# A two-layer decoder with selective scans: preparation operands in PSUM, and VectorE's preparation step behind each slot's scan

## The chip, the core and the metric

One core of a Trainium2 chip runs the whole program in one launch. The engines are named as in the profile: PE is TensorE, DVE is VectorE, ACT is ScalarE, POOL is GpSimd and SP is SyncE, whose queue issues the loads. The metric is the device time of one execution in microseconds (us).

## The reference

A residual stream `x` (16 sequences of 64 tokens, 128 channels: 1024 tokens) passes six sublayers, each followed by a layer norm: selective scan, gated experts, routed experts, four selective-scan blocks with an output projection, attention, and routed experts again. The change concerns the selective scans. One block computes:

```python
xz = xn @ W_in.T
xc, z = jnp.split(xz, 2, axis=-1)            # 256 channels each
xc = silu(causal_depthwise_conv(xc) + conv_b)
dt, B, C = jnp.split(xc @ Wx, [64, 80], axis=-1)
delta = softplus(dt @ Wdt + bdt)
A = -jnp.exp(A_log)                          # 256 x 16
h = jnp.exp(delta_t * A) * h + (delta_t * xc_t) * B_t     # over the tokens, 16 states
y = sum over the 16 states of h * C_t
y = (y + xc * D) * silu(z)
out = y @ W_out.T + x
```

Five such blocks run: one in the first layer, four in the second. Everything is float32, with 128 channels on partitions and tokens along the free axis.

## The kernel before

**Stages and slots.** The 1024 tokens are two halves of 512. A stage is one block on one half, so five blocks make ten stages, 0 to 9. Stages 0 and 1 are the first layer's block, 2 to 9 the second layer's four. Stages 3 to 8 are three turns of a loop that every engine runs (two stages a turn). Between stages 1 and 2 stand the gated and the routed experts, after stage 9 attention and the second routed experts. A stage has 16 slots, one for each state index n.

**What a slot does.** PE spreads row n of B and of C over the partitions (`spread_b`, `spread_c`, L416 and L420) into PSUM. DVE multiplies by B (`mul_b`, L1095, one instruction for each 128 channels, PSUM result) and runs the recurrence (`scan_n`, L1102, two instructions). ACT makes the decays `exp(delta*A)` three slots ahead (`decay`, L827, two instructions) and copies the spread C to SBUF (`copy_c`, L833). POOL multiplies the states by C (`mul_c`, L1391, 128x1024, both inputs in SBUF). PE sums the products over n with an identity matmul (`ysum`, L433), two slots or more behind.

There is one PSUM bank for the spread B. So `spread_b` of slot n+1 waits until both `mul_b` of slot n are done, and DVE has the time of the scan in between to cover it.

**The preparation of the next stage** is woven into the 16 slots of the present one, by tables of slot numbers (`PE_AT`, `ACT_AT`, `VEC_AT`, `POOL_AT`, and `YSUM_AT` for which sums PE does in which slot). In order: `square`, `ms` and `rstd` (the norm), `xn` (DVE, L1064), `conv` of two channel groups (PE, L388, four taps each), `conv_copy` (ACT, L774), `silu` (ACT, `u` of both groups at L779 and L781, then `z` at L784), `z` (PE, L394), `xproj` (PE, L400), `split_bc` (ACT, L789 and L790: the dt rows and the leading bf16 part of B and C), `bc_res` (DVE, L1068), `bc_mid` (ACT, L794), `bc_lo` (DVE, L1072), `dt` (PE, L409), `softplus_in` (ACT, L801 to L803: three instructions for each group, of which the third makes a mask), `softplus` (exp and log, L809 and L811), `series` (ACT, L815), `delta_sum` (POOL, L1385), `small` (DVE, L1076, both inputs in SBUF), and `delta` (DVE, in slot 15: a predicated copy, L1084, and the product `du`, L1086, both inputs in SBUF).

Stage 0's preparation runs alone at the start (`prep_alone`), stage 2's beside the routed experts (tables `PE_BESIDE`, `ACT_BESIDE`, `VEC_BESIDE`). Stages 1 and 9 prepare nothing: stage 1 makes the expert gates instead (masks on DVE, L1122), stage 9 keys and values for the attention. The stage before is finished in the first slots: its last two sums, then `gated` (DVE, slot 2, L1110), `skip` (PE, which overwrites the sums' bank and so waits for `gated`, L428), `out_proj` (PE, L443) and `resid` (DVE, slot 4, L1117).

**Order.** Each engine runs its instructions in the order in which its block of the program writes them, and waits on semaphores. In a slot DVE writes `mul_b`, then what `VEC_AT` names, then `scan_n`. ACT writes `copy_c` of the next slot, then what `ACT_AT` names, then `decay` of slot n+3. WK[0] and WK[1] are the two PSUM banks in which all matmuls of the preparation land.

ACT looks functions up in a table that an ACT_TABLE_LOAD instruction brings in. The kernel asks for the set with log and exp by itself (`log_exp_tables`); where an instruction needs a function that the present set lacks, the compiler puts a load ahead of it.

## Time and profile before

| | |
|---|---|
| three runs | 1182.17, 1182.89, 1185.06 us; median 1182.89 |
| the profiled execution | 1183.61 us, its span 1181.8 us |
| busy over the span | PE 963.0 us (81%), DVE 804.3 (68%), ACT 615.1 (52%), POOL 426.0 (36%) |
| chain that ended last | PE 57%, DVE 23%, issue 12%, ACT 5% |

The profiled execution took 0.72 us more than the median. The shares mix the scan stages with the expert and attention parts, in which DVE has little to do; from 554 to 625 us, one loop stage, DVE is busy for 66.2 us of 71.

### The profile page before, as it was taken

How to read it: one execution, taken by the hardware profiler on the slowest of the kernel's cores; microseconds unless marked ns; L12 is line 12 of the kernel's file. 1: busy time of each engine (PE TensorE's matmuls, PEld its weight loads, DVE VectorE, ACT ScalarE, POOL GpSimd, SP SyncE). 2: the span in 40 equal slices, each digit the busy share in tenths (PEclk: the TensorE clock that was granted, in tenths of full speed). 3: DMA queues.
4: the chain of work that ended last, by engine and by line, in shares of the span. 5: the costliest groups of instructions: out<-in, count | busy, mean ns of one | idle time of the engine just before them, and what ended most of it. 6: DMA issues, size and time to landing. Idle time of an engine off the chain costs nothing.

```text
span 1181.8 us, 9587 instructions
## 1 busy us (share of the span) xinstructions
PE 963.0 (81%) x2648; PEld 408.4 (35%) x2648; DVE 804.3 (68%) x942; ACT 615.1 (52%) x994; POOL 426.0 (36%) x185
## 2 busy tenths in 40 slices
PE   6496778998999788686876958778686797989997
PEld 2132223444443233232332323233232242744443
DVE  0789965435221398989989899998989795533122
ACT  4675342013445567475574756757476383434444
POOL 0456533000000055656565466565655662000000
PEclk9798879999999989898998989989899799989999
DMA  6000000400000001000010000100000003000000
GB/s 208 0 1 35 0 1 0 160 9 1 1 0 1 0 1 35 4 6 0 10 35 10 0 0 9 36 9 0 0 9 0 1 1 142 2 1 0 1 0 18
DMA packets 5565, 22.08 MB, mean 19 GB/s; under 512 B 1136, under 2 KB 1264, under 8 KB 4656
## 3 DMA queue, kind: packets, MB, share of 16 engines
q1 hardware_dynamic: 5520, 21.57, 5.2%
q8 instruction: 17, 0.28, 0.1%
q14 instruction: 28, 0.23, 0.1%
HBM read 21.05 MB, written 0.52 MB: 18 GB/s over the span
## 4 chain that ended last, share of the span: by engine, by line
PE 57%; DVE 23%; issue 12%; ACT 5%; DVEq 1%; POOL 0%; DMA 0%; ACTq 0%; SPq 0%
PE bank L433 12%; DVE arena L1102 11%; PE bank L611 9%; PE bank L635 9%; DVE bank L1095 6%; PE bank L388 6%; PE bank L416 3%; PE bank L576 2%; PE bank L571 2%; DVE arena L1084 2%; PE bank L699 1%; PE bank L420 1%; PE bank L400 1%; PE bank L428 1%; PE bank L409 1%
## 5 line engine op out<-in xcount | busy, mean ns | idle before, releaser
L1102 DVE TENSOR_TENSOR_SCAN arena<-ffw,bank 128x512 f32<-128x512 f32 x320 | 371.7, 1202 | 0.6
L1391 POOL TENSOR_TENSOR arena<-arena,ffw 128x1024 f32<-128x1024 f32 x80 | 188.3, 2353 | 181.4 <-DVE arena L1102 162.5
L1391 POOL TENSOR_TENSOR KE_mid<-arena,ffw 128x1024 f32<-128x1024 f32 x80 | 196.0, 2450 | 140.1 <-DVE arena L1102 133.5
L1095 DVE TENSOR_TENSOR bank<-arena,bank 128x512 f32<-128x512 f32 x320 | 203.4, 681 | 39.8 <-PE bank L416 37.3
L833 ACT ACTIVATE ffw<-bank 128x512 f32<-128x512 f32 x160 | 94.9, 593 | 260.2 <-PE bank L420 258.6
L827 ACT ACTIVATE ffw<-arena,negA 128x504 f32<-128x504 f32 x320 | 208.3, 707 | 13.8 <-DVE arena L1084 13.5
L433 PE MATMUL bank<-KE_mid,const 128*128 128x512 f32 x320 | 174.3, 679 | 3.9 <-POOL KE_mid L1391 3.9
L416 PE MATMUL bank<-parts,bc_sel 96*128 96x512 bf16 x160 | 64.8, 405 | 124.3 <-DVE bank L1095 123.8
L433 PE MATMUL bank<-arena,const 128*128 128x512 f32 x320 | 158.3, 623 | 0.0
L635 PE MATMUL bank<-arena,ffw 128*128 128x512 f32 x256 | 132.1, 599 | 2.8 <-ACT arena L967 2.7
L611 PE MATMUL bank<-X,ffw 128*128 128x512 f32 x256 | 133.0, 603 | 0.0
L1385 POOL TENSOR_TENSOR arena<-arena 128x1024 f32<-128x1024 f32 x10 | 23.6, 2357 | 212.2 <-ACT arena L811 212.2
L433 PEld LDWEIGHTS bank<-KE_mid,const 128*128 128x128 f32 x320 | 68.9, 220 | 87.2 <-issue 73.5
L416 PEld LDWEIGHTS bank<-parts,bc_sel 96*128 96x128 bf16 x160 | 16.0, 100 | 210.7 <-DVE bank L1095 173.9
L433 PEld LDWEIGHTS bank<-arena,const 128*128 128x128 f32 x320 | 62.7, 198 | 67.1 <-issue 57.9
L967 ACT ACTIVATE arena<-bank 128x512 f32<-128x512 f32 x64 | 38.2, 596 | 88.5 <-PE bank L611 88.4
L967 ACT ACTIVATE arena<-bank,b 128x512 f32<-128x512 f32 x64 | 44.0, 687 | 61.1 <-PE bank L611 61.1
L388 PE MATMUL bank<-arena,wconv 128*128 128x512 f32 (+3 forms) x160 | 72.7, 599 | 3.4 <-DVE arena L1062 2.9
L611 PEld LDWEIGHTS bank<-X,ffw 128*128 128x128 f32 x256 | 49.3, 193 | 62.1 <-issue 61.9
L635 PEld LDWEIGHTS bank<-arena,ffw 128*128 128x128 f32 x256 | 48.3, 192 | 61.0 <-issue 52.0
L1277 DVE SCALAR_TENSOR_TENSOR arena<-bank,b,arena 128x512 f32<-128x512 f32 x16 | 12.0, 751 | 79.7 <-PE bank L635 68.8
L420 PE MATMUL bank<-parts,bc_sel 96*128 96x512 bf16 x160 | 64.1, 401 | 2.1 <-ACT ffw L833 2.1
(160 smaller groups left out, 1022.4 us busy)
## 6 DMA issues: line engine op xcount, KB each, us to landing
ffw<-in_w SPq DMA_DIRECT2D x4, 2048.0 KB, 11.6
wconv<-in_conv_w SPq DMA_DIRECT2D x5, 512.0 KB, 4.3
late<-in_late SPq DMA_DIRECT2D x10, 256.0 KB, 2.6
early<-in_early SPq DMA_DIRECT2D x5, 499.0 KB, 3.5
pio<-in_pin SPq DMA_DIRECT2D x1, 1024.0 KB, 12.3
pio<-in_pout SPq DMA_DIRECT2D x1, 1024.0 KB, 14.4
bc_sel<-in_bc_sel SPq DMA_DIRECT2D x1, 768.0 KB, 9.5
X<-in_x SPq DMA_DIRECT2D x1, 512.0 KB, 3.7
```

What stands on the lines that cost most here:

```text
L388: last = mm(w3[:, :, back:SEQ], wconv[:, TAPS - 1 - back, c * P:(c + 1) * P], xn[:, :, 0:SEQ - back], start=(back == 0), stop=(back == TAP ...
L416: mm(BB, bc_sel[:, n * P:(n + 1) * P], parts[h][:], start=True, stop=True).then_inc(b_ready, 1)
L420: mm(CC, bc_sel[:, (NST + n) * P:(NST + n + 1) * P], parts[h][:], start=True, stop=True).then_inc(c_ready, 1)
L433: last = mm(Y[:, c], ident, G[n % G_RING][:, c], start=False, stop=(n == NST - 1))
L611: mm(bank[:, u % 2], w1[:, e, c * P:(c + 1) * P], half(X, h), start=True, stop=True).then_inc(ff_h, 1)
L635: mm(bank[:, 3 + E % OUT_RING], w2[:, E % NE, c], HB[(u - 1) % 2], start=(c == 0), stop=(c == FC - 1)).then_inc(ff_out, 1)
L827: last = A(o, d, ACT.Exp, scale=negA[h][:, c * NST + n:c * NST + n + 1])
L833: A(CS[n % CS_RING], CC, ACT.Identity).then_inc(cs_ready, 1)
L967: A(HB[u % 2], bank[:, u % 2], func, **{n: b[:, i:i + 1] for n, b in bias.items()}).then_inc(ff_act, 1)
L1095: V.tensor_tensor(DBU[:, c], DU[h][:, c], BB, ALU.mult).then_inc(dbu_ready, 1)
L1102: V.tensor_tensor_scan(H[n % H_RING][:, c], DA[:, n % DA_RING, c], DBU[:, c], 0.0, ALU.mult, ALU.add).then_inc(scan_done, 1)
L1391: G_.tensor_tensor(G[n % G_RING], H[n % H_RING], CS[n % CS_RING].unsqueeze(1).broadcast_to([P, CH, HALF]), ALU.mult).then_inc(g_ready, 1)
```

## The change

It does five things.

- **Operands.** The reciprocal root of the norm (`rstd`, from stage 2's preparation on), the residue of B and C (`bc_res`, read by `bc_mid` and `bc_lo`) and the softplus mask go to the PSUM banks WK instead of SBUF. With them `xn`, `bc_lo` and the predicated copy read one input from PSUM. The copy becomes two of 512 columns, each with its own step ("delta0", "delta1").
- **DVE.** In slots 0 to 14 the scan stands right behind `mul_b`, and what the slot prepares or finishes stands behind the scan. Slot 15 is as before.
- **z.** `xproj` comes before the two `z` products, which now share WK[1], one behind the other; ACT's two `z` activations stand in slots 9 and 10, by themselves.
- **PE.** The last two sums of the stage before are done in slots 0 and 1, one each; `skip` is in slot 2; the sums and the dt products are dealt out anew.
- **Beside the routed experts** the units of stage 2's preparation change; its `delta` moves from `VEC_BESIDE` 13 to 15, the last one, and the last layer norm's matmul waits for "delta1" instead of "mask1".

```diff
-PE_AT = {"out": 3, "ms": 5, "conv0": 6, "conv1": 7, "z": 8, "xproj": 9, "dt": 10}
+PE_AT = {"skip": 2, "out": 3, "ms": 5, "conv0": 6, "conv1": 7, "xproj": 8, "z0": 9, "z1": 10, "dt": 11}
...
-                pe.wait_ge(act_prep, act_step(s, "z0"))
+                pe.wait_ge(act_prep, act_step(s, "u0"))
...
+                pe.wait_ge(act_prep, act_step(s, ("u1", "z0")[c]))
+                mm(WK[1], early[:, E_WIN + 256 + c * P:E_WIN + 256 + (c + 1) * P], XN, start=True, stop=True).then_inc(pe_prep, 1)
...
-                    pe.wait_ge(act_prep, act_step(s, "dt_copy"))
+                    pe.wait_ge(act_prep, act_step(s, "z1"))
...
-                    if fin and n == 0:
-                        last_ysums(s - 1)
-                    if n == 1:
+                    if fin and n < YSUM_LAG:
+                        ysum(s - 1, NST - YSUM_LAG + n)
+                    if n == PE_AT["skip"]:
...
+            def silu_z(s, h, c):
+                z = UZ[h][:, 2 * HALF:4 * HALF]
+                act.wait_ge(pe_prep, pe_step(s, f"z{c}"))
+                A(half(z, c), WK[1], ACT.Silu).then_inc(act_prep, 1)
+                if c == 1:
+                    log_exp_tables()
...
-                A(DU[h][:, c], WK[1 - c], ACT.Relu, bias=neg_bdt[:, c:c + 1], scale=-1.0).then_inc(act_prep, 1)
+                A(WK[1 - c], WK[1 - c], ACT.Relu, bias=neg_bdt[:, c:c + 1], scale=-1.0).then_inc(act_prep, 1)
...
-                    V.scalar_tensor_tensor(XN, half(X, h), g, RSTD, ALU.mult, ALU.mult).then_inc(vec_prep, 1)
+                    V.scalar_tensor_tensor(XN, half(X, h), g, WK[1], ALU.mult, ALU.mult).then_inc(vec_prep, 1)
...
-                V.tensor_tensor(parts[h][64:96], RES[32:64], parts[h][32:64], ALU.subtract).then_inc(vec_prep, 1)
+                V.tensor_tensor(parts[h][64:96], WK[0][DTR:96], parts[h][32:64], ALU.subtract).then_inc(vec_prep, 1)
...
-                V.copy_predicated(d, du.bitcast(I32), SER).then_inc(vec_prep, 1)
+                for c in range(CH):
+                    V.copy_predicated(half(d, c), WK[1 - c].bitcast(I32), half(SER, c)).then_inc(vec_prep, 1)
...
                     mul_b(s, n, h)
+                    if n + 1 < NST:
+                        scan_n(s, n)
...
-                    scan_n(s, n)
+                    if n + 1 == NST:
+                        scan_n(s, n)
```

The instructions of ACT in slots 8 and 9 of stage 2, before (`copy_c`, then `silu` with both `z`, `decay`, `copy_c`, `split_bc`, `decay`; "bank" is PSUM, "ffw" holds the decays and the copies of C):

```order
L833 ACTIVATE ffw<-bank 128x512
L779 ACT_TABLE_LOAD
L779 ACTIVATE arena<-bank,early 128x512
L781 ACTIVATE arena<-arena 128x512
L784 ACTIVATE arena<-bank 128x512 x2
L749 ACT_TABLE_LOAD
L827 ACTIVATE ffw<-arena,negA0 128x8x63 x2
L833 ACTIVATE ffw<-bank 128x512
L789 ACTIVATE arena<-bank 64x512
L790 ACTIVATE parts1<-bank 32x512
L827 ACTIVATE ffw<-arena,negA0 128x8x63 x2
```

and with the change, from the same `copy_c` of slot 8 to the `decay` of slot 9 (L829 is `decay`, L835 `copy_c`, L784 and L785 `split_bc`, L790 `silu_z`):

```order
L835 ACTIVATE ffw<-bank 128x512
L778 ACT_TABLE_LOAD
L778 ACTIVATE arena<-bank,early 128x512
L780 ACTIVATE arena<-arena 128x512
L829 ACT_TABLE_LOAD
L829 ACTIVATE ffw<-arena,negA0 128x8x63 x2
L835 ACTIVATE ffw<-bank 128x512
L784 ACTIVATE arena<-bank 64x512
L785 ACTIVATE parts1<-bank 32x512
L790 ACT_TABLE_LOAD
L790 ACTIVATE arena<-bank 128x512
L829 ACT_TABLE_LOAD
```

The decays, which need exp, now stand between activations that need silu: slots 8 to 10 hold six table loads (two each) where two stood. The same holds for the preparations in stages 0 and 3 to 8.

DVE from slot 13 to 15 of stage 2, before (L1095 `mul_b`, L1102 `scan_n`, L1076 `small`, L1084 and L1086 `delta`):

```order
L1095 TENSOR_TENSOR bank<-arena,bank 128x512 x2
L1076 SCALAR_TENSOR_TENSOR arena<-arena 128x1024
L1102 SCALAR_TENSOR_TENSOR arena<-ffw,bank 128x512 x2
L1095 TENSOR_TENSOR bank<-arena,bank 128x512 x2
L1083 MEMSET held 128x1
L1084 COPY_PREDICATED arena<-arena 128x1024
L1086 TENSOR_TENSOR arena<-arena 128x1024
L1102 SCALAR_TENSOR_TENSOR arena<-ffw,bank 128x512 x2
```

and with the change (L1108 `mul_b`, L1115 `scan_n`, L1088 `small`, L1097 and L1099 `delta`):

```order
L1108 TENSOR_TENSOR bank<-arena,bank 128x512 x2
L1115 SCALAR_TENSOR_TENSOR arena<-ffw,bank 128x512 x2
L1088 SCALAR_TENSOR_TENSOR arena<-arena 128x1024
L1108 TENSOR_TENSOR bank<-arena,bank 128x512 x2
L1095 MEMSET held 128x1
L1097 COPY_PREDICATED arena<-bank,arena 128x512 x2
L1099 TENSOR_TENSOR arena<-arena 128x1024
L1115 SCALAR_TENSOR_TENSOR arena<-ffw,bank 128x512 x2
```

`small` moved behind the scan of slot 14, and the copy reads its mask from PSUM ("bank") and is done in two.

PE at the start of stage 3, before (L416 and L420 the spreads, L433 the sums of the stage before, L428 `skip`; ISA and REGISTER_ALU rows are waits):

```order
L416 MATMUL bank<-parts1,bc_sel 128x512
L420 MATMUL bank<-parts1,bc_sel 128x512
L431 ISA
L433 MATMUL bank<-KE_mid,const 128x512 x2
L431 REGISTER_ALU
L433 MATMUL bank<-KE_mid,const 128x512 x2
L297 ISA
L416 MATMUL bank<-parts1,bc_sel 128x512
L420 MATMUL bank<-parts1,bc_sel 128x512
L425 ISA
L426 ISA
L428 MATMUL bank<-arena,late1 128x512 x2
```

and with the change (L415 and L419 the spreads, L432 the sums), up to where `skip` follows:

```order
L415 MATMUL bank<-parts1,bc_sel 128x512
L419 MATMUL bank<-parts1,bc_sel 128x512
L430 ISA
L432 MATMUL bank<-KE_mid,const 128x512 x2
L297 ISA
L415 MATMUL bank<-parts1,bc_sel 128x512
L419 MATMUL bank<-parts1,bc_sel 128x512
L430 REGISTER_ALU
L432 MATMUL bank<-KE_mid,const 128x512 x2
L297 ISA
L415 MATMUL bank<-parts1,bc_sel 128x512
L419 MATMUL bank<-parts1,bc_sel 128x512
```

The spread for slot 2 moved ahead of the second of the two sums.

## Rows read from the trace of the kernel before

**Rows 1.** The page's groups: line, operation, count | busy, mean ns | idle before, releaser.

```profile
L1095 DVE TENSOR_TENSOR bank<-arena,bank 128x512 f32<-128x512 f32 x320 | 203.4, 681 | 39.8 <-PE bank L416 37.3
```

**Rows 2.** Timeline of DVE, end of stage 4 to end of stage 5 (start, length).

```profile
546.52 1.26 DVE L1095 TENSOR_TENSOR bank<-arena,bank 128x512 f32<-128x512 f32 x2
...
562.00 1.29 DVE L1095 TENSOR_TENSOR bank<-arena,bank 128x512 f32<-128x512 f32 x2 [1.28 <-PE bank L416]
...
566.97 1.29 DVE L1095 TENSOR_TENSOR bank<-arena,bank 128x512 f32<-128x512 f32 x2 [0.24 <-PE bank L416]
...
579.02 2.05 DVE L1064 SCALAR_TENSOR_TENSOR arena<-X,early,arena 128x512 f32<-128x512 f32 x1
580.99 2.32 DVE L1102 TENSOR_TENSOR_SCAN arena<-ffw,bank 128x512 f32<-128x512 f32 x2
583.23 1.26 DVE L1095 TENSOR_TENSOR bank<-arena,bank 128x512 f32<-128x512 f32 x2
...
594.95 1.29 DVE L1095 TENSOR_TENSOR bank<-arena,bank 128x512 f32<-128x512 f32 x2 [1.39 <-PE bank L416]
598.02 0.69 DVE L1068 TENSOR_TENSOR arena<-bank,parts 32x512 f32<-32x512 f32 x1 [1.78 <-ACT parts L790]
...
602.29 1.90 DVE L1072 TENSOR_TENSOR parts<-arena,parts 32x512 bf16<-32x512 f32 x1
...
614.48 1.47 DVE L1076 SCALAR_TENSOR_TENSOR arena<-arena 128x1024 f32<-128x1024 f32 x1
...
618.11 1.26 DVE L1095 TENSOR_TENSOR bank<-arena,bank 128x512 f32<-128x512 f32 x2
619.29 2.66 DVE L1084 COPY_PREDICATED arena<-arena 128x1024 f32<-128x1024 int32 x1
...
621.98 1.23 DVE L1086 TENSOR_TENSOR arena<-arena 128x1024 f32<-128x1024 f32 x1
```

**Rows 3.** Timeline of POOL in the same stage.

```profile
601.29 2.35 POOL L1391 TENSOR_TENSOR arena<-arena,ffw 128x1024 f32<-128x1024 f32 x1 [5.16 <-DVE arena L1102]
...
612.51 2.35 POOL L1385 TENSOR_TENSOR arena<-arena 128x1024 f32<-128x1024 f32 x1
614.83 3.32 POOL L1391 TENSOR_TENSOR KE_mid<-arena,ffw 128x1024 f32<-128x1024 f32 x1
618.41 2.34 POOL L1391 TENSOR_TENSOR KE_mid<-arena,ffw 128x1024 f32<-128x1024 f32 x1 [0.26 <-DVE arena L1102]
```

**Rows 4.** Timeline of DVE at the start, with POOL idle.

```profile
37.87 1.29 DVE L1084 COPY_PREDICATED arena<-arena 128x1024 f32<-128x1024 int32 x1
```

**Rows 5.** Timeline of ACT, slots 8 to 12 of stage 5.

```profile
589.11 0.60 ACT L833 ACTIVATE ffw<-bank 128x512 f32<-128x512 f32 x1 [1.41 <-PE bank L420]
589.72 1.28 ACT L779 ACT_TABLE_LOAD   x1
...
593.54 1.28 ACT L749 ACT_TABLE_LOAD   x1
594.83 1.32 ACT L827 ACTIVATE ffw<-arena,negA 128x504 f32<-128x504 f32 x2
...
610.01 1.06 ACT L811 ACTIVATE arena<-arena 128x1024 f32<-128x1024 f32 x1
```

**Rows 6.** Chain of waits in stage 5: start, us, what.

```profile
581.49 3.35 PE bank L388 x8
...
592.88 1.72 PE bank L433 x4
```

**Rows 7.** Timeline of DVE in stage 9, slots 4 and 7.

```profile
933.27 0.17 DVE L1136 MEMSET arena<- 64x128 f32 x1 [2.81 <-POOL arena L1399]
...
946.18 1.29 DVE L1095 TENSOR_TENSOR bank<-arena,bank 128x512 f32<-128x512 f32 x2 [3.19 <-PE bank L416]
```

**Rows 8.** Timeline of DVE in stage 0, the second instruction of its `xn`.

```profile
63.01 0.86 DVE L1062 TENSOR_SCALAR arena<-arena,early 128x512 f32<-128x512 f32 x1
```

**Rows 9.** Timeline of PE, the last layer norm of the routed experts.

```profile
407.54 1.10 PE L540 MATMUL bank<-arena,const 128*128 128x512 f32 x2 [1.67 <-DVE arena L1283]
```

78 lines of the change are left out of this document (41 added, 37 removed).

## The prediction

> **What bounds the kernel now.** I read the page's groups first, then the timelines of DVE, POOL, ACT and PE over one loop stage, then the chain of waits there. The reader is to see that in a scan stage DVE hardly rests: a bare slot is `mul_b` 1.18 us (618.11 to 619.29) and the scan 2.24 (580.99 to 583.23), 3.42 together [rows 2], and 16 of them are 54.7. The stage takes 71.59 (546.52 to 618.11, the same `mul_b` a stage apart) [rows 2]. The other 16.9 us are the matter of this change: preparation on DVE, and waits. Of its idle time ahead of `mul_b` nearly all, 37.3 of 39.8 us, is for PE's spread of B [rows 1].
>
> Second thing to see: some DVE instructions are long because POOL is at work. The predicated copy takes 2.66 us beside a POOL product, 1.29 alone [rows 2, 4]; it starts at 619.29, POOL's product ends at 620.75, the copy 1.20 later [rows 2, 3]. `bc_lo` likewise ends 0.55 after POOL's product at 603.64 [rows 2, 3]. These have two inputs in SBUF. `mul_b` at 618.11, one input in PSUM, runs through the start of the same product in its usual 1.26 [rows 2, 3]. In turn POOL's product at 614.83 takes 3.32 instead of 2.35, because `small` holds it up until 615.95; it ends 2.20 after that [rows 2, 3]. So when both wait at the end of a POOL instruction, DVE goes first there.
>
> **The change part by part, for one loop stage.** Time 0 is the start of `mul_b` in slot 6.
>
> *Slot 2.* Before, the spread for slot 2 stood behind two sums; DVE waited 1.28 and then 0.24, 1.7 with the semaphores' latencies [rows 2]. Now one sum stands ahead of it and the other in slot 1. `gated`, which needs both, comes after a scan more, so nothing is late next: **-1.7**.
>
> *xn.* 1.97 (579.02 to 580.99) [rows 2] becomes an ordinary 0.6, half of `mul_b`'s pair, since its second SBUF input is gone: **-1.4**.
>
> *Slots 7 to 10.* `xn` now stands behind the scan, so conv0 has only one bare slot, 3.42, to run in before DVE wants the next spread, and needs 3.35 [rows 6] plus a spread and two latencies: waits of about 0.6 and 0.4 in slots 8 and 9. conv1 ends at 11.3. From there ACT's `copy_c`, table load, two `u` take 3.7 (0.6 + 1.3 + three times 0.6) [rows 5], so `u0` ends at 15.0; xproj takes 1.72 as a sum does [rows 6] and the spread for slot 10 stands behind it: `mul_b` starts at 17.3 instead of 15.2, a wait of 2.1. `bc_res` then finds its operand (0.6). Together 3.7. Before, the two waits of 1.39 and 1.78 with `bc_res` make 4.1 [rows 2]: **-0.4**.
>
> *bc_lo.* 1.9 plus a little becomes 0.7, with one input in PSUM [rows 2]: **-1.3**.
>
> *ACT's slots 8 to 12.* Here it costs. Four more table loads, each 1.28 and 1.29 to the next instruction (593.54 to 594.83) [rows 5], 5.2 us. Counted from `copy_c` of slot 9 at 11.9: six loads 7.7, four decay pairs 4.9, five copies 2.7, thirteen short activations 7.7, exp and log 2.1, so the log ends at 37.2. Before, the same piece ran from 589.11 to 611.07, or 33.2 after its `mul_b` of slot 6 at 577.8 (579.02 less 1.18) [rows 2, 5]: 4 us later in the stage, although ACT then waits for nothing. Behind it on PE: the second `z` waits for ACT's first, dt0 for its second, and the spreads stand behind them. By 0.9 to 1.9 us each for sums, z, dt and spreads, `mul_b` waits 0.6, 1.6 and 0.5 in slots 12, 13 and 14, where it waited for nothing: **+2.6**.
>
> *small.* It needs `series`, an activation behind the log, and stands behind scan 14, which ends at 38.4. POOL's `delta_sum` starts with the log's end and holds the port to 39.6 (2.35) [rows 3]. `small` ends 1.09 after that, as it did after the same instruction before (614.86 to 615.95) [rows 2, 3]: its slot loses 2.2 instead of 1.4: **+0.85**.
>
> *delta.* Counting from `small`'s end: POOL's product of slot 13 was pending, so it runs to +2.2. `mul_b` is done at +1.1, the two copies, unhindered at 1.29 [rows 4] and a little for the second instruction, at +2.4. So `du`, still with two SBUF inputs, comes 0.2 too late for the gap at +2.2: POOL's product of slot 14, ready as well, has begun and runs to +4.55. `du` ends at +5.7. From `mul_b` 15 to scan 15 that is 5.7, where before it was 5.0 (618.11 to 621.98, and `du`'s 1.14): **+0.7**. The trace has no copy with a mask in PSUM. Bounds: unhindered like `mul_b`, or held until the gap like the copy before; I take the first, the nearest by operands.
>
> Sum: -1.7 - 1.4 - 0.4 - 1.3 + 2.6 + 0.85 + 0.7 = **-0.65** a loop stage, six times **-3.9**.
>
> The rest. Stage 2 has no `gated` wait, but lost more for its tenth spread: **-0.3**. Stage 0 neither has that wait nor SBUF-bound `xn`; it pays slots 8 to 15, +2.4, and the second instruction of its `xn` (0.86, one SBUF input and output, which alone is held in part by POOL) [rows 8] now falls into POOL's product: +1.3, so **+3.7**. In stage 1 the int cast and a mask meet POOL's products, another mask no longer does: **+0.9**; from slot 6 PE and ACT set its pace, which the change leaves. In stage 9 the ones for V waited 2.81 us for POOL [rows 7]; now a scan stands ahead of them and hides that, and with PE hardly idle behind it the key products run at the full clock, so that the wait of 3.19 in slot 7 goes [rows 7]: **-6.6** together with slot 2. Beside the routed experts, `delta` now follows the last sum, and the layer norm's matmul (which started 0.15 after that sum, at 407.54) [rows 9] waits for the two copies: **+1.3**. At the very start dt0 waits for ACT's second `z`: **+1.6**, an estimate from the order of the same instructions (0 to 3).
>
> No DMA moves. Sum: -3.9 - 0.3 + 3.7 + 0.9 - 6.6 + 1.3 + 1.6 = -3.3: from the profiled 1183.6 to 1180.3, and with that execution 0.7 over the median, **1180**.
>
> **Two rules of the Trainium skill.** On the loads the rows say: 1.28 us, and the next instruction 0.01 later [rows 5]. "ScalarE: Activation LUTs", section "What ACT_TABLE_LOAD costs", gives the same 1283 ns and adds a drain of about 1380 ns for every change of set; by that, four more loads would cost another 5.5 us in each of eight stages, some 44 us, and the kernel would take about 1224. The rows before show no such drain, so the sum goes without. On the port: the rows show two-SBUF-input instructions waiting for POOL's whole instruction, and a one-input one not [rows 2, 3]. "SBUF — State Buffer", section "Who interferes with whom", says that an instruction of DVE with at most one SBUF input does not contend with GpSimd, and that issue order decides who blocks. By the first the copies run freely, by the second `du` loses; both as in the sum.
>
> **The rivals.**
> 1. *`du` finds the port free* (it comes a little earlier, or POOL's second product a little later than 0.2 us). Then it ends at +3.5, not +5.7: 2.2 in each of eight stages (0, 2 to 8), 18 us: **1162**. For it: the margin is 0.2 us. Against: the distances are fixed once `small` sets them.
> 2. *The copies hold the port all the same* (the change doesn't do what it says). They start at +2.2, end at +3.5, POOL's next product slips into the gap before `du`, which ends at +6.95: +1.25 in eight stages: **1190**, slower. It decides if a copy's time beside POOL is over about 1 us.
> 3. *The loads cost more than their own length.* If each had to wait until the engine is empty, by rows between nothing and one activation, 0.6: 4 x 0.6 x 8 = 19 us: **1199**. Against it, 593.54 to 594.83 [rows 5].
> 4. My chain through ACT is 1 us a stage too short or too long: 8 us either way, which widens the forecast.
>
> **How the numbers follow.** No change from 1182.9 means within 0.3%, 1179.3 to 1186.4; less than that a measurement of this kernel hardly tells. Forecast 0.53, its own range 1173 to 1188, nearly half of it below 1179.3, a third within; rival 1 0.25; rival 2 0.16; rival 3 0.06. Faster 0.25 + 0.53 x 0.44 = 0.48; same 0.53 x 0.36 + 0.03 = 0.22; slower the rest, 0.30. Range 1162 to 1190: it leaves out half of rival 1's lower side, rival 3 and the upper end of rival 2.
>
> **What would show it.** Right: six loads in slots 8 to 10; `xn` and `bc_lo` at 0.7; no idle in slot 2; waits before `mul_b` in slots 8 to 10 and again in 12 to 14; `small` and `du` at over 2 us each and ending 1.1 after a POOL instruction; a stage near 70.9. Wrong: `du` at 1.2 (rival 1), copies over 1 us (rival 2), gaps around the loads (rival 3). If ACT has time left in slot 12, or the spreads come sooner behind the sums, the forecast is too high; if `z` waits longer on PE, too low.

## The result, and the profile after

The changed kernel took **1190.75 us** (median of 19 runs, 1181.52 to 1193.79), the kernel before beside it 1184.73 (19 runs, 1182.17 to 1187.05): ratio 1.0036, interval 1.0018 to 1.0053. It is slower by 0.2 to 0.5%; the two medians lie 6.0 us apart. The forecast was 1180 with 1162 to 1190. Ten of the 19 runs lie between 1190.7 and 1193.8, nine between 1181.5 and 1186.7; the profiled execution, 1182.5, is of the lower group, so one of the upper group (e13 below, 1193.1) is shown beside it. The ratios leave out runs over 1.5% above a kernel's fastest, which are two of e7's six, its profiled one among them, and two of e8's twelve.

A slip in the sections ahead: the stretch from 554 to 625 us, which [rows 2], [rows 3], [rows 5] and [rows 6] put in stage 5, is stage 4 (stage 3 begins at 482.30, stage 4 at 553.81).

The groups of the page after, the row that answers to [rows 1]; DVE's idle time ahead of `mul_b` went from 39.8 to 61.5 us:

```profile
L1108 DVE TENSOR_TENSOR bank<-arena,bank 128x512 f32<-128x512 f32 x320 | 205.1, 686 | 61.5 <-PE bank L415 61.0
```

The timeline of DVE over stage 4 after (start, length, and in brackets idle time before), for [rows 2]:

```profile
557.52 1.26 DVE L1108 TENSOR_TENSOR bank<-arena,bank 128x512 f32<-128x512 f32 x2
...
567.77 1.25 DVE L1123 TENSOR_TENSOR arena<-bank,arena 128x512 f32<-128x512 f32 x2
...
573.20 1.29 DVE L1108 TENSOR_TENSOR bank<-arena,bank 128x512 f32<-128x512 f32 x2 [0.74 <-PE bank L415]
...
584.08 0.72 DVE L1076 SCALAR_TENSOR_TENSOR arena<-X,early,bank 128x512 f32<-128x512 f32 x1
...
588.83 1.29 DVE L1108 TENSOR_TENSOR bank<-arena,bank 128x512 f32<-128x512 f32 x2 [0.59 <-PE bank L415]
...
598.22 1.29 DVE L1108 TENSOR_TENSOR bank<-arena,bank 128x512 f32<-128x512 f32 x2 [2.07 <-PE bank L415]
...
606.07 0.69 DVE L1084 TENSOR_TENSOR parts<-bank,parts 32x512 bf16<-32x512 f32 x1
...
612.20 1.29 DVE L1108 TENSOR_TENSOR bank<-arena,bank 128x512 f32<-128x512 f32 x2 [1.61 <-PE bank L415]
...
619.52 2.02 DVE L1088 SCALAR_TENSOR_TENSOR arena<-arena 128x1024 f32<-128x1024 f32 x1
...
622.66 0.73 DVE L1097 COPY_PREDICATED arena<-bank,arena 128x512 f32<-128x512 int32 x1
...
623.29 0.71 DVE L1097 COPY_PREDICATED arena<-bank,arena 128x512 f32<-128x512 int32 x1
624.04 3.12 DVE L1099 TENSOR_TENSOR arena<-arena 128x1024 f32<-128x1024 f32 x1
...
629.32 1.26 DVE L1108 TENSOR_TENSOR bank<-arena,bank 128x512 f32<-128x512 f32 x2
```

Nearly all stands as forecast: no idle in slot 2, `xn` 0.72, `bc_lo` 0.69, waits of 0.59 and 2.07 in slots 8 and 10, 1.61 in slot 13, `small` and `du` long. One row does not: the wait of 0.74 at 573.20, in slot 4. What PE does ahead of it, in its timeline:

```profile
565.90 0.38 PE L419 MATMUL bank<-parts,bc_sel 96*128 96x512 bf16 x1
569.17 3.68 PE L427 MATMUL bank<-arena,late 128*128 128x512 f32 x4 [2.90 <-DVE arena L1123]
572.64 0.42 PE L415 MATMUL bank<-parts,bc_sel 96*128 96x512 bf16 x1
```

The skip products (line 427) wait 2.90 for `gated`, which now stands behind the scan, and then take 3.68: the granted clock is 0.52 from 569.17 to 572.64, so they run at 1.2 GHz and not at 2.4. The spread of slot 4 stands behind them. In the kernel before they waited too, 2.55 in each of the six loop stages, and took 1.98 each time; here is stage 4:

```profile
564.63 1.98 PE L428 MATMUL bank<-arena,late 128*128 128x512 f32 x4 [2.55 <-DVE arena L1110]
```

So it is not the wait by itself that is new, but the clock behind it.

The stretches of the program, first of the changed kernel's profile (stages 0 and 1, the experts, stages 3 to 8, the tail), then of e13's (stages 0 and 1, the tail). Columns: stretch and length, busy time of PE, PEld, DVE, ACT, POOL, the granted clock as a share of 2.4 GHz, DMA share, GB/s:

```profile
41.95:113.27 71.32, 54.26 (x124) 20.92 (x124) 66.10 (x74) 52.79 (x82) 38.55 (x16) 0.89 0.04 15
113.27:194.80 81.53, 60.93 (x142) 21.86 (x142) 66.39 (x78) 34.10 (x60) 42.62 (x17) 0.90 0.00 1
194.80:416.46 221.66, 206.35 (x485) 89.22 (x484) 71.28 (x104) 71.90 (x124) 4.95 (x3) 0.96 0.06 23
...
485.72:916.25 430.53, 346.20 (x804) 138.78 (x804) 395.02 (x452) 298.86 (x462) 252.42 (x105) 0.93 0.03 9
...
975.82:1180.70 204.88, 185.04 (x767) 91.73 (x765) 70.00 (x98) 84.98 (x128) 6.53 (x3) 0.97 0.06 24
```

```profile
42.34:116.63 74.29, 57.40 (x124) 21.97 (x124) 66.11 (x73) 52.81 (x82) 38.59 (x16) 0.84 0.05 14
116.63:206.18 89.55, 68.04 (x142) 24.06 (x142) 66.37 (x78) 34.13 (x60) 42.60 (x17) 0.81 0.00 0
...
982.52:1191.30 208.78, 189.14 (x767) 95.67 (x765) 69.95 (x99) 85.05 (x128) 6.54 (x3) 0.93 0.06 23
```

The same cut of every profile that is used below (us; a stage runs from `mul_b` of slot 0 to the next stage's, stages 1 and 9 to the end of their last scan; "start" and "tail" are what lies outside):

| kernel | start | stage 0 | stage 1 | experts | stage 2 | 3 to 8 | stage 9 | tail | span |
|---|---|---|---|---|---|---|---|---|---|
| before | 40.53 | 67.66 | 88.29 | 216.46 | 69.36 | 430.07 | 64.68 | 204.75 | 1181.8 |
| after, profiled | 41.95 | 71.32 | 81.53 | 221.66 | 69.26 | 430.53 | 59.57 | 204.88 | 1180.7 |
| after, e13 | 42.34 | 74.29 | 89.55 | 217.57 | 69.26 | 429.89 | 59.62 | 208.78 | 1191.3 |
| e2 | 42.76 | 68.31 | 83.41 | 220.13 | 68.32 | 421.91 | 64.29 | 205.77 | 1174.9 |
| e3 | 40.14 | 69.27 | 78.16 | 219.37 | 69.32 | 418.50 | 59.62 | 208.72 | 1163.1 |
| e6 | 42.50 | 73.88 | 82.94 | 218.67 | 70.36 | 433.92 | 57.93 | 205.10 | 1185.3 |
| e9 | 42.07 | 71.32 | 88.89 | 217.66 | 69.25 | 425.64 | 57.93 | 204.54 | 1177.3 |
| e14 | 43.41 | 73.02 | 76.54 | 220.12 | 69.24 | 425.67 | 57.93 | 207.27 | 1173.2 |
| e15 | 40.77 | 70.52 | 84.02 | 222.32 | 68.88 | 414.23 | 57.93 | 208.73 | 1167.4 |
| e16 | 41.49 | 69.29 | 82.98 | 219.36 | 67.60 | 416.52 | 57.93 | 207.33 | 1162.5 |
| e17 | 40.90 | 69.28 | 76.57 | 216.44 | 67.63 | 416.54 | 57.93 | 206.41 | 1151.7 |

The six loop stages gained nothing (430.07 to 430.53) where 3.9 were forecast. The two executions of the changed kernel differ by 10.6 us in stage 0, stage 1, the experts and the tail, and not in the loop.

### The profile page after: what moved, and what is told of

The parts are those of the page before. It is cut to its first block, busy times and chain, and to the rows that moved or that the text cites. A ratio compares the mean times of both kernels' runs of the same rounds, so it can differ in the third digit from the quotient of the medians.

```text
span 1180.7 us, 9618 instructions
## 1 busy us (share of the span) xinstructions
PE 976.7 (83%) x2648; PEld 411.2 (35%) x2648; DVE 797.6 (68%) x952; ACT 654.1 (55%) x1026; POOL 428.5 (36%) x185
## 4 chain that ended last, share of the span: by engine, by line
PE 52%; ACT 16%; DVE 15%; issue 14%; POOL 2%; DMA 0%; DVEq 0%; ACTq 0%; SPq 0%; POOLq 0%
PE bank L611 9%; PE bank L635 9%; PE bank L432 8%; DVE arena L1115 7%; PE bank L388 6%; DVE bank L1108 3%; ACT ffw L829 3%; PE bank L576 2%; PE bank L571 2%; PE bank L427 2%; ACT L790 2%; ACT L829 2%; PE bank L415 2%; PE bank L698 1%; PE bank L419 1%
## 5 line engine op out<-in xcount | busy, mean ns | idle before, releaser
L1115 DVE TENSOR_TENSOR_SCAN arena<-ffw,bank 128x512 f32<-128x512 f32 x320 | 371.6, 1202 | 0.3
L1108 DVE TENSOR_TENSOR bank<-arena,bank 128x512 f32<-128x512 f32 x320 | 205.1, 686 | 61.5 <-PE bank L415 61.0
L835 ACT ACTIVATE ffw<-bank 128x512 f32<-128x512 f32 x160 | 94.6, 591 | 226.3 <-PE bank L419 226.3
L829 ACT ACTIVATE ffw<-arena,negA 128x504 f32<-128x504 f32 x320 | 208.1, 706 | 4.4 <-DVE arena L1097 4.0
L432 PE MATMUL bank<-KE_mid,const 128*128 128x512 f32 x320 | 176.0, 685 | 4.2 <-POOL KE_mid L1408 4.2
L432 PE MATMUL bank<-arena,const 128*128 128x512 f32 x320 | 153.0, 609 | 0.0
L415 PE MATMUL bank<-parts,bc_sel 96*128 96x512 bf16 x160 | 65.7, 411 | 64.2 <-DVE bank L1108 64.2
L432 PEld LDWEIGHTS bank<-KE_mid,const 128*128 128x128 f32 x320 | 69.7, 220 | 78.6 <-issue 65.4
L432 PEld LDWEIGHTS bank<-arena,const 128*128 128x128 f32 x320 | 60.7, 193 | 72.5 <-issue 58.8
L419 PE MATMUL bank<-parts,bc_sel 96*128 96x512 bf16 x160 | 66.0, 412 | 23.7 <-ACT ffw L835 23.7
L611 PEld LDWEIGHTS bank<-X,ffw 128*128 128x128 f32 x256 | 49.4, 194 | 62.5 <-issue 61.5
L1295 DVE TENSOR_TENSOR arena<-bank,arena 128x512 f32<-128x512 f32 x16 | 11.1, 692 | 81.4 <-PE bank L635 76.2
```

Source lines behind the costliest of these rows:

```text
L415: mm(BB, bc_sel[:, n * P:(n + 1) * P], parts[h][:], start=True, stop=True).then_inc(b_ready, 1)
L419: mm(CC, bc_sel[:, (NST + n) * P:(NST + n + 1) * P], parts[h][:], start=True, stop=True).then_inc(c_ready, 1)
L432: last = mm(Y[:, c], ident, G[n % G_RING][:, c], start=False, stop=(n == NST - 1))
L611: mm(bank[:, u % 2], w1[:, e, c * P:(c + 1) * P], half(X, h), start=True, stop=True).then_inc(ff_h, 1)
L829: last = A(o, d, ACT.Exp, scale=negA[h][:, c * NST + n:c * NST + n + 1])
L835: A(CS[n % CS_RING], CC, ACT.Identity).then_inc(cs_ready, 1)
```

## The experiments

**Both kernels as they stand.** e1, e5, e11 and e13 are the changed kernel as it stands, e12 the one before.

> The changed kernel once more, for a profile of an execution of its upper group (its 19 runs fall into 1181.5 to 1186.7 and 1190.7 to 1193.8; the profiled one, 1182.5, is of the lower). Theory A, the gap lies in stage 1, whose expert-gate turns pace the slots: five turns of 5.2 us and three of 7.0 in the profiled execution, so an execution of the upper group has all turns at 6.9 to 7.0, stage 1 some 86 to 88 us instead of 79.2 at a lower granted clock, and every other stretch as it was to 0.5 us. Theory B, it lies in the loop stages: each of the eight stages 2 to 9 is about 1 us longer (72.8 instead of 71.8) and stage 1 is 79 in both. Theory C, it lies beside the routed experts: 232 instead of 224 there. An execution of the lower group would again show 79 / 71.8 / 224.

> The changed kernel again, one look for a profile of its upper group. Two profiles of the lower group stand so far, spans 1180.7 and 1183.6: they differ in stage 1 (mul_b of slot 0 to the end of the last scan, 81.5 and 84.9), in the stretch of the experts up to stage 2 (221.7 and 217.5) and in the tail behind the last scan (201.8 and 205.6), not in the loop stages (71.7 in both). Theory A: one of the upper group (over 1190) has 88 to 90 in stage 1, and the sum of experts and tail at 423. Theory B: loop stages of 72.5 and more. Theory C: the long value in experts and tail at once, 221.7 and 205.6, with stage 1 at 85.

> The changed kernel, one look more for an execution of the upper group. Theory A: over 1189, with stage 1 at 88 or more (all its turns at the low clock), loop stages at 71.7. Theory B: loop stages over 72.3.

> The kernel before, one look, to see which of its stretches vary between executions. In its profile the loop stages vary from 70.9 to 72.8, stage 1 is 88.3, the experts 216.5, the tail 201.7. If the turns of stage 1 are always at the low clock there, 88 again; experts and tail together 418 to 423.

> The changed kernel, one look more. The time is the sum of four stretches that each take one of two lengths: stage 0 71.3 or 72.7, stage 1 81.5 to 88.1, experts 217.5 or 221.7, tail 201.8 or 205.7. An execution over 1190 has the long value in stage 0, stage 1 and the tail; loop stages 71.7 as ever.

Measured: e1 1191.57 (10 runs, 1182.44 to 1193.39), ratio 1.005 (1.0031 to 1.007); its profile and those of e5 and e11 are of executions at 1185.4, 1184.7 and 1187.3. Only e13, 1193.1, fell into the upper group. e12 gave the kernel before stretch for stretch as in its first profile (stage 1 88.27, experts 216.49, tail 204.76), but for the start, 41.99 against 40.53. Theory A holds in part: stage 1 is the largest difference (81.5, 84.9, 84.9, 88.1, 89.6 in the five profiles of the changed kernel), but stage 0 and the tail have long and short values too; theory B falls, the loop stages were 71.6 to 71.8 in all five.

In stage 1 the slots follow a ring through the gate products: spread, ACT's copies, the next gate product, two sums (line 432). At the full clock the sums take 1.98 and a turn 5.2 us, at the low one 3.4 and 6.9. PE in the changed kernel's first profile, one turn, then the same in e13:

```profile
151.08 1.13 PE L452 MATMUL bank<-arena,const 64*128 64x512 f32 x4 [1.76 <-ACT gate_bc L841]
152.14 1.99 PE L432 MATMUL bank<-KE_mid,const 128*128 128x512 f32 x4
```

```profile
152.20 1.13 PE L452 MATMUL bank<-arena,const 64*128 64x512 f32 x4 [1.76 <-ACT gate_bc L841]
153.26 3.40 PE L432 MATMUL bank<-KE_mid,const 128*128 128x512 f32 x4
```

In stage 0 it is conv0 (line 388), which slot 8's spread stands behind; the first row is the profiled execution, the second e13's:

```profile
68.84 3.59 PE L388 MATMUL bank<-arena,wconv 128*128 128x512 f32 x8 [3.12 <-DVE arena L1074]
```

```profile
69.23 6.54 PE L388 MATMUL bank<-arena,wconv 128*128 128x512 f32 x8 [3.13 <-DVE arena L1074]
```

In the tail it is the end of the attention, again the profiled execution and then e13's; one part of the 3.9 us is 1.80 and 2.69 for the same 32 products:

```profile
1033.92 1.80 PE L715 MATMUL bank<-arena 128*64 128x18 f32 x32 [1.14 <-DVE arena L1364]
```

```profile
1040.55 2.69 PE L715 MATMUL bank<-arena 128*64 128x18 f32 x32 [1.13 <-DVE arena L1364]
```

**e2 and e3: each half of the change alone.** e2 keeps the operands and tables of the changed kernel and puts the scan behind the preparation step again; e3 is the kernel before with the scan first, skip in slot 2, one late sum each in slots 0 and 1 and the sums of slots 2 to 5 dealt out anew (the second diff, to the kernel before). So both halves hold PE's part of the change.

```diff
                     mul_b(s, n, h)
-                    if n + 1 < NST:
-                        scan_n(s, n)
...
-                    if n + 1 == NST:
-                        scan_n(s, n)
+                    scan_n(s, n)
```

```diff
-                    if fin and n == 0:
-                        last_ysums(s - 1)
-                    if n == 1:
+                    if fin and n < YSUM_LAG:
+                        ysum(s - 1, NST - YSUM_LAG + n)
+                    if n == 2:
                         skip(s, h, layer)
...
                     mul_b(s, n, h)
+                    if n + 1 < NST:
+                        scan_n(s, n)
...
-                    scan_n(s, n)
+                    if n + 1 == NST:
+                        scan_n(s, n)
```

> The changed kernel with VectorE's old order (each slot's preparation step ahead of the scan), PSUM operands and tables kept. My reading of the terms: xn -1.4 and bc_lo -1.3 a stage stay, small is 1.4 instead of 2.2, the wait of 0.74 in slot 4 goes since gated comes a scan earlier, but conv0 starts a scan earlier too. If the new place behind the scan is what costs, a loop stage is 70.0 to 71.0 and the time 1172 to 1182. If the loads and the longer chain through ACT cost, whatever the order, the loop stage is 71.8 or more and the time 1185 to 1195. Stage 1, with its masks ahead of the scan again: 86 in theory A, and one group of times; 79 in the others.

> The kernel before with the scan ahead of the preparation step on VectorE, the skip products in slot 2 and one late sum each in slots 0 and 1; operands in SBUF, both z beside each other, two table loads. If the order alone brings what slot 2 lost (-1.7 a stage) and the loads cost (+2.6 in slots 12 to 14), a loop stage is 70.5 to 71 and the time about 1176. If the order costs (slot 4 waits for the skip products, small blocked by POOL), the stage is 72 to 73 and the time 1185 to 1195. Stage 1 as in the changed kernel: 79 in a quick execution, 86 to 88 in a slow one (theory A), two groups of times.

Measured: e2 1176.34 (1173.49 to 1181.41), ratio 0.9941 (0.9919 to 0.9964), loop stages 70.1 to 71.1. e3 **1169.41** (1164.54 to 1176.76), ratio 0.9887 (0.9859 to 0.9914), loop stages 69.4 or 70.4. e2 lies in the first of its expected ranges, e3 below both of its own. So each half gains, and together they gain nothing. Not all of it is the operands' or the order's: slots 1 to 3 take 11.4 in both halves and 12.9 in the kernel before, and this 1.4 is PE's part, which both hold. The loop stage is 1.4 shorter in e2 (mean 70.3) and 2.2 in the quicker stages of e3. PE's part alone was not run. DVE in e3, stage 4:

```profile
571.40 0.73 DVE L1064 SCALAR_TENSOR_TENSOR arena<-X,early,arena 128x512 f32<-128x512 f32 x1
...
605.49 2.77 DVE L1076 SCALAR_TENSOR_TENSOR arena<-arena 128x1024 f32<-128x1024 f32 x1
...
609.38 2.31 DVE L1084 COPY_PREDICATED arena<-arena 128x1024 f32<-128x1024 int32 x1
...
611.73 1.23 DVE L1086 TENSOR_TENSOR arena<-arena 128x1024 f32<-128x1024 f32 x1
```

POOL's timeline there:

```profile
571.72 2.63 POOL L1394 TENSOR_TENSOR KE_mid<-arena,ffw 128x1024 f32<-128x1024 f32 x1 [1.06 <-DVE arena L1102]
```

`xn` takes 0.73 here with two operands in SBUF: right behind the scan it starts 0.32 ahead of POOL's product, which waits for the same scan, and it is POOL that is held up (2.63 instead of 2.35). `bc_lo` takes 0.68 in the same way. The order alone gives what the PSUM operands were to give for these two (-1.4 and -1.3), and the operands alone give it too (in e2 0.74 and 0.69). In the changed kernel the gain is there once, and beside it stands the price of what came with the operands: the four more table loads and the split `z`.

skip, behind a wait of 2.90 in stages 4 and 5 of e3, is at the full clock in the one and at the low one in the other, and this is the difference between 69.4 and 70.4:

```profile
557.35 1.98 PE L428 MATMUL bank<-arena,late 128*128 128x512 f32 x4 [2.90 <-DVE arena L1110]
...
626.78 3.46 PE L428 MATMUL bank<-arena,late 128*128 128x512 f32 x4 [2.90 <-DVE arena L1110]
```

**e4: the old order in stage 1 alone.**

```diff
-                    if n + 1 < NST:
+                    if n + 1 < NST and not gates:
...
-                    if n + 1 == NST:
+                    if n + 1 == NST or gates:
```

> The changed kernel with VectorE's old order in stage 1 alone (the gate stage: the masks ahead of the scans). Theory A: stage 1 is at the slow pace always, 86 us, and the runs form one group at 1189 to 1192, with the lower group gone. Theory B or C: stage 1 is 79 to 86 and two groups remain 8 us apart. In any case the other stretches don't change by more than 0.3 each.

Measured: 1191.25 (1186.51 to 1191.97), stage 1 88.21, near the changed kernel's median. None of its six runs is below 1186, where nine of 29 of the changed kernel are; six are few to tell that from chance. With the changed order in stage 1 some executions keep more of the turns at the full clock (81.53, 84.92); e2, with the old order there, had 83.41 once, so the old order doesn't exclude them.

**e6: the mask of the copies in SBUF again.**

```diff
-            pe.wait_ge(vec_prep, vec_step(2, "delta1"))
+            pe.wait_ge(act_prep, act_step(2, "mask1"))
...
-                A(WK[1 - c], WK[1 - c], ACT.Relu, bias=neg_bdt[:, c:c + 1], scale=-1.0).then_inc(act_prep, 1)
+                A(DU[h][:, c], WK[1 - c], ACT.Relu, bias=neg_bdt[:, c:c + 1], scale=-1.0).then_inc(act_prep, 1)
...
-                for c in range(CH):
-                    V.copy_predicated(half(d, c), WK[1 - c].bitcast(I32), half(SER, c)).then_inc(vec_prep, 1)
-                vec.wait_ge(vec_prep, vec_step(s, "delta1"))
+                V.copy_predicated(d, du.bitcast(I32), SER).then_inc(vec_prep, 1)
+                vec.wait_ge(vec_prep, vec_step(s, "delta"))
```

> The changed kernel with the mask of the predicated copies in SBUF and one copy, as before; the other PSUM operands stay. Theory D, the free copies let POOL's product of slot 14 in ahead of du: then the copy is held to the end of POOL's instruction (2.3 us, as in e3), du follows at once at 1.23 instead of 3.12, a loop stage is 70.8 (-1.0), and the layer norm beside the experts, which waits for the mask alone, starts 1.4 earlier: some 1181. Rival, the free copies are a gain as the prediction had it: the copy costs 2.3 instead of 1.4 and du stays at 3.1, stage 72.7, some 1199.

Measured: 1188.23 (1186.9 to 1192.76), ratio 1.0046 (1.003 to 1.0062), most loop stages 72.1. In these skip took 1.98, so that the stage to compare is 70.94 of e9 below, and the mask in SBUF costs 1.1, nearly all of it in slot 15 (8.92 against 7.85). DVE in stage 4:

```profile
624.73 2.31 DVE L1096 COPY_PREDICATED arena<-arena 128x1024 f32<-128x1024 int32 x1
...
627.08 3.22 DVE L1098 TENSOR_TENSOR arena<-arena 128x1024 f32<-128x1024 f32 x1
```

Theory D falls: the copy is held as it said, but `du` is held as well. The prediction's account of the port stands: copies with a mask in PSUM run free, and what blocks `du` is not they but that two of POOL's products still stand behind `small`. In e3 POOL began the first of them ahead of `small`, which then took 2.77, and `du` takes 1.23. Beside the experts the layer norm no longer waits for the copies, and from the start of the last sum to `mul_b` of stage 2 it is 6.35 (411.64 to 417.99), as before 6.24 (406.70 to 412.94); in e1, with the wait, 7.99.

**e7 and e8: the z order of before, and skip one slot later.** e7 puts both `z` behind conv1 and ahead of xproj, so that a stage has two loads; the sums on PE are dealt out as in e3, the PSUM operands and DVE's order stay.

```diff
-PE_AT = {"skip": 2, ..., "xproj": 8, "z0": 9, "z1": 10, "dt": 11}
+PE_AT = {"skip": 2, ..., "z": 8, "xproj": 9, "dt": 11}
...
-ACT_PREP = [..., "u0", "dt_copy", "bc_hi", "z0", "bc_mid", "z1", "abs0", ...]
+ACT_PREP = [..., "u0", "z0", "z1", "dt_copy", "bc_hi", "bc_mid", "abs0", ...]
```

e8, in which sum 0 also moves from slot 3 to slot 4:

```diff
-                    if n == PE_AT["skip"]:
+                    if n == (PE_AT["skip"] + 1 if nxt is not None else PE_AT["skip"]):
```

> The changed kernel with both z behind conv1 and ahead of xproj as before, so that ACT's two silu of z stand beside those of u and a stage has two table loads instead of six; PSUM operands and the scan-first order stay. Theory E, the loads and the split z make the waits of slots 12 to 14 (0.18, 1.61, 0.34): they go, the waits of slots 8 to 10 grow by 0.8 as in e3, small waits for POOL to 2.8 as there: loop stage 70.5 to 71.2, time 1181 to 1187. Rival, those waits come from dt1 behind bc_lo and not from the loads: they stay, stage 72 or more, time 1191 or more.

> The changed kernel with the skip products one slot later on PE (slot 3, behind the spread of slot 4) in the stages that prepare a next one, so that a late gated or a low granted clock in them can't hold the spread of slot 4. Theory F, the wait of 0.74 before mul_b in slot 4 is what the loop stage lost against the forecast: it goes, stage 71.0 to 71.1, time 5 less than the changed kernel beside it. Rival: the late products hold the spread of slot 5 in its place: stage 71.5 to 72.5, no gain.

Measured: e7 1174.87 (six runs, 1165.41 to 1185.02); ratio 0.9889 (0.9857 to 0.9921). Its profile, of the slowest run, has loop stages of 71.66: the waits of slots 12 to 14 are down to 0.2, but PE's second `z` and the sums behind it run low, and slot 10 waits 4.13. So this profile does not settle theory E; e15 does. e8 1187.86 (1173.25 to 1191.77), ratio 1.0011 (0.9987 to 1.0036): the wait of slot 4 is gone in its profile, slots 4 to 6 lose it again (1.1 more than in e9), stage 71.73 as the rival said. Moving the products doesn't help; their length does the harm.

**e9 and e10: PE kept busy.** Products of constants into a free bank, read by nobody: in e9 three ahead of skip (stages 1 and 3 to 9), in e10 four more at the turn of a stage.

```diff
+                    if fin and n == PE_AT["skip"]:
+                        for _ in range(3):
+                            mm(WK[0], ident, const[:, 0:HALF], start=True, stop=True)
                     if n == PE_AT["skip"]:
```

> The changed kernel with three products more on PE in the finishing stages 1 and 3 to 9, of constants into a free bank, ahead of the skip products of slot 2, where PE idles 2.9 us for gated (0.9 each at the full clock, 2.7 in all); nothing reads them. Theory G, the skip products take 3.6 to 3.7 us instead of 1.98 because the granted clock has fallen by then, and that is the wait of 0.74 in slot 4: with PE busy there the clock stays, skip is 1.98, the wait goes, a loop stage is 71.0, stage 9 is 2 us shorter, the time 6 to 8 under the changed kernel. Rival, the clock falls for what lies earlier, or the products themselves run low (5.4 us) and skip behind them: stage 72 to 74, slower.

> The same, and four products more behind the last copy of delta, at the turn from one stage to the next, where PE idles 4 us. Theory G: the first late sum of a stage (3.3 to 3.6 us now) also runs in 1.9, which nobody waits for, so the stage stays at 71.0; the executions lie closer together than those of the changed kernel, since fewer low stretches are left to begin at one place or another. Rival as for e9; and if products in the idle time change nothing, the clock follows something other than PE's idle time here.

Measured: e9 1183.61 (1179.18 to 1185.61), ratio 0.9996 (0.9986 to 1.0005), its loop stages 70.93 to 70.95, stage 9 57.93. PE in stage 4:

```profile
568.73 2.74 PE L486 MATMUL bank<-const 128*128 128x512 f32 x6
571.79 1.98 PE L427 MATMUL bank<-arena,late 128*128 128x512 f32 x4 [0.32 <-DVE arena L1126]
```

Theory G holds: with PE busy while it waits for `gated`, skip is at the full clock, slot 4 waits for nothing, and the stage is what the prediction had, 70.94. Of e9's eleven runs none is above 1185.7; stage 1 is 88.89 in this profile, so the rest of the spread is elsewhere. e10 1183.26 (1178.97 to 1184.75), ratio 0.9982 (0.9972 to 0.9992): the first late sum takes 1.88 as expected, the stages are 70.95 to 70.98, nothing more. The runs lie closer than the changed kernel's, 5.8 us against 12.3, but so do e9's, 6.4. Products at the turn alone were not run, so whether the pause there has a part in the low clock of skip stays open.

**e14: PE kept busy in stage 1 too.** As e9, and in each gate turn two products with a block of zeros, added to `Y`.

```diff
                     if gates and 4 <= n < 4 + NE:
+                        for c in range(CH):
+                            mm(Y[0:64, c], ident[0:64, 64:P], const[0:64, 0:HALF], start=False, stop=False)
                         gate_sums(n - 4)
```

> As e9, with two products of zeros more in each turn of stage 1's gate loop (64 x 64, added to Y, so that Y stays), where PE idles 1.76 us for ACT's copy of the gates. Theory A: a turn is 6.9 instead of 5.2 because its two sums run at the low clock that comes of these pauses; with PE busy the turns stay at 5.2 to 5.5, stage 1 is 78 to 81, the time 1174 to 1178, and the executions lie closer together. Rival: the clock stays low, the products take 3.6 and lengthen each turn: stage 1 over 95, time over 1190.

Measured: **1173.32** (1168.9 to 1175.2), ratio 0.9904 (0.9887 to 0.9921). Stage 1 at a granted clock of 0.98, and one turn on PE:

```profile
116.43:192.97 76.54, 71.02 (x180) 24.62 (x180) 66.27 (x78) 34.10 (x60) 42.65 (x17) 0.98 0.00 1
```

```profile
147.09 1.93 PE L500 MATMUL bank<-const 64*64 64x512 f32 x4
148.95 1.13 PE L452 MATMUL bank<-arena,const 64*128 64x512 f32 x4
150.01 1.98 PE L432 MATMUL bank<-KE_mid,const 128*128 128x512 f32 x4
```

Two products more a turn, and the stage is 12 us shorter than in e9. Theory A is shown for its main part: without PE's pauses of 1.76 us for ACT's copy the low clock of stage 1 is gone, here and in e17 and e18. With them it comes in some turns and not in others.

**e15 and e16: the parts with the low skip taken out.** e15 is e7 with e9's products, e16 is e3 with them.

> The z order of before with PSUM operands (as e7: two table loads a stage) and the three products of e9 ahead of skip, so that the low clock of skip is no part of it. Theory E (the loads and the split z cost the waits of slots 12 to 14, 2.1, and small 0.8, against 0.8 more in slots 8 to 10): loop stage 68.8 to 69.8, against 70.94 in e9. Rival, they cost nothing: 70.9 as e9. The executions closer together than in e7.

> The order of e3 (scan first, operands in SBUF, two loads) with the three products of e9 ahead of skip. In e3's profile skip ran at the full clock, so a loop stage stays at 69.4, none at 70.4; the median comes down from 1169 to 1165 to 1168 if e3's slower executions were those with a low skip; unchanged if they come of stage 1 and the tail.

Measured: e15 1167.26 (four runs, 1164.16 to 1169.25), ratio 0.9853 (0.9839 to 0.9868), loop stage 69.04 against 70.94 in e9. The slots behind ACT's chain, 11 to 13, give back 2.0 and `small` 0.8, the waits of slots 8 and 10 take 0.9. DVE in stage 4, slots 10, 13 and 14:

```profile
596.26 1.29 DVE L1108 TENSOR_TENSOR bank<-arena,bank 128x512 f32<-128x512 f32 x2 [2.44 <-PE bank L415]
...
608.70 1.29 DVE L1108 TENSOR_TENSOR bank<-arena,bank 128x512 f32<-128x512 f32 x2 [0.22 <-PE bank L415]
...
615.56 1.25 DVE L1088 SCALAR_TENSOR_TENSOR arena<-arena 128x1024 f32<-128x1024 f32 x1
```

Theory E holds: the split `z` with its four loads, and the order of xproj and of the sums on PE that came with it, costs 1.9 a stage (the parts are not told apart). e16 1164.3 (five runs, 1163.4 to 1170.67), ratio 0.9849 (0.9829 to 0.9869), loop stages all 69.4.

**e17 and e18: what gained, together.** e16 and e15 with e14's products in stage 1.

> The order of e3 with the products of e9 ahead of skip and those of e14 in stage 1's gate turns: every part that gained alone, without PSUM operands. From e16 (median 1164.3, stage 1 83.0 in its profile) stage 1 falls to 76.5 to 77.5 as in e14: 1157 to 1160. Rival: the gains of e14 come of the changed kernel's own phase of the clock and not of the pauses; then stage 1 stays at 78 to 88 and the time at 1164.

> The same with the PSUM operands and the z order of before (e15 with the products in stage 1). Loop stages 69.0 against 69.4 of e17, stage 0 1.2 longer, experts 222 against 219 in the profiles: 1157 to 1161, even with e17. Rival as for e17: 1167.

Measured: e17 **1153.98** (five runs, 1153.53 to 1154.49), ratio 0.9751 (0.9737 to 0.9764); e18 1157.59 (1152.87 to 1159.56), ratio 0.9784 (0.977 to 0.9797). Both beat both kernels by 2% and more. The parts add up (stage 1 76.57 and 76.56). e17's five runs lie within 1 us, e18's, with the same two pauses filled, within 6.7; so filling them isn't all that sets the spread. The kernel before with these products alone was not run: its stage 1 has low turns too, so part of the gain may be had without the change.

## Why the prediction was wrong, point by point

**The step that failed** is the one on slot 2: `gated` "comes after a scan more, so nothing is late next". The skip products are late next. PE stands still 2.90 for `gated`, and then runs them at 1.2 GHz; 3.68 instead of 1.98 holds the spread of slot 4 by 0.74. The loop stage was to be 70.94 and is 71.6 to 71.8; with PE kept busy (e9) it is 70.94. In six loop stages that is 4.4 us. Stage 9 lost 1.64 the same way (59.57 against 57.93 in e9; forecast -6.6, measured -5.1, in e9 -6.75). Between the medians, the change was to bring -3.3 and brought +6.0; e9's is 0.4 under the kernel before beside it, so 6.4 of the 9.3 go with the products and 2.9 are left.

**The terms on the clock that were missing.** The sum reckoned with the clock at one place, stage 9's key products, and was right there: 3.78 in the kernel before, behind a wait of PE of 4.31, and 1.98 with the change, and the wait of slot 7 is gone (the first row is the kernel before, the second the changed kernel):

```profile
938.36 3.78 PE L493 MATMUL bank<-pio,wqkvo 64*128 64x512 f32 x4
```

```profile
939.86 1.98 PE L492 MATMUL bank<-pio,wqkvo 64*128 64x512 f32 x4
```

Everywhere else it took the durations on PE as fixed, without a reason. Against e13 it misses 2.9 in stage 0 (conv0 6.54, forecast +3.7, measured +6.6) and 4.0 in the tail, which was not touched and has no term. Together with 3.7 in the loop stages (-3.9 forecast, -0.2 in e13) and 1.5 in stage 9 that is 12.1 of the 12.8 between the forecast -3.3 and e13's +9.5 (1191.3 less 1181.8). Stage 1 was to lose 0.9 by the cast and the masks; from slot 6 PE and ACT "set its pace, which the change leaves". In e13 it lost 1.3, but the pace is two paces, and the profiled execution gained 6.8. Why conv0 and the tail ran low in e13 and not in the profiled execution stays open. The forecast was made against one execution of a kernel whose executions lie within 5 us; those of the changed kernel spread over 12.

**What held.** At the start the stretch from `conv_copy` to the first `mul_b` is 21.8 in both profiles of the kernel before and 23.7 in all five of the changed one, +1.9 (forecast +1.6; the start as a whole, +1.4 and +1.8, also holds what lies ahead of `conv_copy`, which varied by 1.5 in the kernel before); stage 0 +3.66 in the profiled execution (+3.7); stage 2 -0.1 (-0.3); the experts +1.1 in e13 (+1.3), and e6 shows the cause, the layer norm's wait for the copies (in the profiled execution they took 4.1 more than in e13, at a granted clock of 0.96). Inside the loop stage the waits of slots 8 to 10 were 0.59, 0.27 and 2.07 (forecast 0.6, 0.4, 2.1), those of slots 12 to 14 0.18, 1.61 and 0.34 (0.6, 1.6, 0.5). The log ends 37.4 behind `mul_b` of slot 6 (forecast 37.2, though its terms add up to 37.0), so rival 4 fell. `small` and `du` end 1.1 behind a POOL instruction, as forecast: in POOL's timeline, which answers to [rows 3], `delta_sum` ends at 620.45 and `small` at 621.54, the two products at 626.07 and `du` at 627.16.

```profile
618.10 2.35 POOL L1402 TENSOR_TENSOR arena<-arena 128x1024 f32<-128x1024 f32 x1 [4.94 <-ACT arena L813]
620.41 5.66 POOL L1408 TENSOR_TENSOR KE_mid<-arena,ffw 128x1024 f32<-128x1024 f32 x2
```

Term by term, the loop stage of e9 less the mean one of the kernel before, by the time from one `mul_b` to the next (us):

| slots | what | forecast | measured |
|---|---|---|---|
| 1 to 3 | the sums and `gated` | -1.7 | -1.4 |
| 6 | `xn` | -1.4 | -1.3 |
| 7 to 10 | conv0 to `bc_res` | -0.4 | 0.0 |
| 11 to 13 | `bc_lo`, waits behind ACT | -1.3 + 2.6 | +1.3 |
| 14 | `small` | +0.85 | +0.6 |
| 15 | `delta` | +0.7 | +0.2 |
| all 16 | the stage | -0.65 | -0.74 |

Each term is right to some 0.5; that the sum is right to 0.1 is partly luck, since the errors cancel.

**The rivals.** Rival 1 (`du` free, 1162) fell: 3.12. Rival 2 (the copies hold the port) fell by its mechanism, 0.73 and 0.71 in the middle of POOL's products, though 1190, its time, is the one measured: a right number for another cause. "SBUF — State Buffer" of the Trainium skill, section "Who interferes with whom", has it that an instruction of DVE with at most one SBUF input, outside the modes in which it uses two ports for one tensor, doesn't contend with GpSimd; here the two copies of 512 columns with their mask in PSUM (0.73 and 0.71) against the one of 1024 in e6 with all in SBUF (2.31) agree. Rival 3 (more than their own length for the loads) fell too; ACT's timeline, one of the six loads of stage 4:

```profile
607.62 1.28 ACT L748 ACT_TABLE_LOAD   x1
608.92 1.32 ACT L829 ACTIVATE ffw<-arena,negA 128x504 f32<-128x504 f32 x2
```

A load takes 1.28 and the decay starts 0.02 after it. The drain of some 1380 ns that "ScalarE: Activation LUTs" of the Trainium skill, section "What ACT_TABLE_LOAD costs", adds to every switch to another set is not in any row here. What the split `z` and its loads cost behind ACT's chain, 2.0 in slots 11 to 13 and 0.8 at `small` (e15 against e9), the sum had as +2.6 and +0.85: somewhat too much.

**What the sum could not show.** -1.4 and -1.3 for `xn` and `bc_lo` came out as forecast, 0.72 and 0.69, but e3 has them from the order alone, 0.73 and 0.68, and e2 from the operands alone. The two halves of the change remove the same wait at these two; the sum added up one gain and both prices.
